# The first part's row maxima move from the attention's start into the scan's drain

## The chip, the cores and the metric

The kernel runs on the 8 cores of one Trainium2 chip. The program is the same on each; a core computes 256 of the 2048 rows of the output, interleaved in groups of 16 rows out of each 128. The first layer is computed by every core for all 2048 rows, the second one for its own rows only. No core exchanges data with another. The metric is the device time of the slowest core, in microseconds (us).

## The reference

Two residual layers over x of shape (1, 2048, 256), each with a layer norm, an attention part and a feed-forward part:

```python
xn = _layernorm(x)
x = x + mamba2(xn, W_in, conv_w, ...) + einsum('btd,rde->bte', xn, factors) / sqrt(8) + bias
xn = _layernorm(x)
x = x + attention(xn, Wq, Wk, Wv, Wo) + mixture(xn, w_router, w_gate, w_up, w_down, w_sh_*)
```

The first layer's mixer is a chunked selective scan (8 heads of 64, state 64). The second layer's attention has 16 heads of 16 in 4 groups, with rotary positions and a causal softmax; its mixture has 16 experts, 4 of them per row, and a shared one. What the change touches is the softmax: `att = einsum('bthgd,bshd->bhgts', qg, k) / sqrt(16)`, masked, and its row maxima.

## The kernel before

There are two phases, one program block each, and no engine starts the second one before all engines have ended the first. `mixer_phase` walks over the 16 row tiles of 128 rows (NC = 16) in steps c = 0 to 18; each step has three places at which TensorE takes work from a ring of two PSUM banks. The last three steps (16, 17, 18) are the drain: the scan has ended, and what is left is the last tiles' projections and transpositions, and the fills of the first half of the stacked keys (`ka`, `kd`) and queries (`qa`, `qd`) of the attention, which TensorE transposes and ScalarE or VectorE copies to `s.kT`, `s.qT`. The last three ring entries are the transposition of row tile 15 (`tr2`), its keys and values (`kv`) and the second projection of the own rows (`qp`); `qp` needs `own_low(1)` of VectorE, which needs ScalarE's copy of `tr2`. Each engine's queue is in program order.

`own_phase` computes the attention for the core's own rows in 8 parts: 4 key groups times 2 halves of the rows. A part of the first half has 6 chunks of scores (widths 256, 512, 512, 256, 512, 512), one of the second half 14. For each chunk TensorE computes scores into a PSUM bank (`maximum`, line 1620, with a mask product on line 1623 on the diagonal) and VectorE takes their maximum over the row (`part_maximum`, line 1892). Behind the last chunk of a part `row_maximum` (lines 1897 to 1903) makes the negative row maximum in two parts, TensorE turns it into two rows of the query operand (`shifts`, line 1631), ScalarE copies these (line 1775), and only then can the part's scores proper (`scores`, line 1642) be computed, so that ScalarE's exponential (line 1782) needs no further shift. Then come products with the values (line 1659).

The order of TensorE's queue is written out: first nine chunks (0 to 8, those of part 0 and half of part 1), with 12 dummy products and `shifts(0)` behind chunk 7 and 8 dummy products behind chunk 8 (`keep_warm`, line 1585); then a loop over units n, in which each unit of scores is followed by one or two chunks of later parts, by values of unit n - 2, and from n = 2 on by two fills a time of the second half's keys and queries (`late`, lines 124, 137 and 116), and later by the experts' products. Before the first of these fills stand 6 more dummy products (`LATE_WARM`). The fills need the stacked keys of the last rows: GpSimd rotates them (lines 167 to 178), ScalarE rounds them (line 182), GpSimd takes the rest (line 188), and ScalarE (line 1808) and VectorE (line 1944) each copy a half. VectorE does its copy behind the maxima of parts 0 and 1. SyncE issues the first three experts' weights and the output weights at the start of the phase (lines 1532, 1533).

PSUM has 8 banks. In the first phase they are named B_CB, B_XTR, B_SEG, B_YD, B_YO, B_ST (0 to 5) and the ring (6, 7); in the second B_S (0, 1), B_MAX (2, 3), B_PV 4, B_MISC 5, B_GU 6, B_DOWN 7. The first eight chunks use banks 2, 3, 6 and 7 in turn.

Of the kernel before, what the change touches and what calls it, by code (L numbers as in the profile page):

```python
# [192 lines left out]
                                s.key_pj[:, b % 2, :, KW:KV].rearrange("p t (g d) -> p t g d", g=HKV), ACT.Copy)  # L193


NC = T // P
START_WARM = (6, 5, 5)

# [8 lines left out]
def wait(eng, sem, n):  # L207

    if n > 0:
        eng.wait_ge(sem, n)  # L210
# [12 lines left out]
for g in range(HKV):  # L223
# [4 lines left out]
OWN_ROWS = {(NC - 1, 1): [0, 1, 2, 3], (NC - 1, 2): [4, 5, 6], (NC - 1, 3): [7], (NC, 1): [8, 9], (NC, 2): [10], (NC, 3): [11, 12],  # L228
            (NC + 1, 1): [13], (NC + 1, 3): [14], (NC + 2, 1): [15]}
OWN_BANKS = (B_SEG, B_ST)  # L230


def tr2_ahead(c):
# [50 lines left out]
def mixer_phase(nc, a, s):  # L284

    ctx = ExitStack()
    with ctx:
# [155 lines left out]
        def _(pool):  # L443
# [31 lines left out]

            nc.gpsimd.memset(s.fixed[:, 0, :], 1.0)
            nc.gpsimd.memset(s.fixed[:, 1, :], 0.0)
            nc.gpsimd.memset(s.values[:, :, :, DH:DH + 1], 1.0)
            nc.gpsimd.memset(s.values[:, :, :, DH + 1:OW], 0.0).then_inc(values_set, 1)
            pool.wait_ge(masks_set, 11)  # L480
# [296 lines left out]
        def _(dve):  # L777
# [180 lines left out]
            def own_low(half):  # L958

                dve.wait_ge(ring_act, taken_by_act("tr2", (half + 1) * NT // OT - 1, 0))  # L960
                here = slice(half * P, (half + 1) * P)
                nc.vector.tensor_tensor(s.xo_lo[:, :, here], xo_raw[:, :, here], s.xo_hi[:, :, here].bitcast(F32), ALU.subtract).then_inc(own_lo, 1)

            def fills(c, place):

                for kind, b, n in slots(c, place):
                    if kind in ("kd", "qd"):
                        dve.wait_ge(ring_mm, SLOT[kind, b, n] + 1)
                        bank = bank_of((kind, b, n))
                        dst, src = key_place(s.kT[0], bank, n) if kind == "kd" else query_place(s.qT[0], bank, n)  # L970
                        nc.vector.tensor_copy(dst, src).then_inc(ring_dve, 1)
# [60 lines left out]
            for c in range(LAST_STEP):  # L1032
# [50 lines left out]
                if 0 <= c - 2 < NC:  # L1083
                    second_norm(c - 2)
                fills(c, 2)
                if ahead and j == 0:
                    convolve(b, [0, 1])
                if ahead and j == 1:
# [32 lines left out]
                    own_low(0)  # L1121
                if c == NC + 1:
                    own_low(1)
                if beyond and j == 2:
                    for q in range(HALVES):
                        low_parts(b + 1, q)

        @block.tensor
        def _(pe):
# [145 lines left out]
            def own_rows(tiles):  # L1275

                for t in tiles:
# [6 lines left out]
                    if j == KEYS // P - 1:  # L1284
                        i.then_inc(own_mm, 1)

            pe.wait_ge(s.ident_ready, 1)
            pe.wait_ge(masks_set, 11)
            first = block_slots(0)
# [30 lines left out]
            for c in range(LAST_STEP):  # L1320
                if c < NC:
                    chunk_back(c)
                if 0 <= c - 1 < NC:
                    y_transposed(c - 1)
                for slot in slots(c, 1):
                    ring(slot)
                own_rows(OWN_ROWS.get((c, 1), []))
                if c + 1 < NC:
                    chunk_front(c + 1)
                if c + 2 < NC:  # L1330
                    segments(c + 2, 0)
                for slot in slots(c, 2):
                    ring(slot)
                own_rows(OWN_ROWS.get((c, 2), []))
                if 0 <= c - 1 < NC:
                    projected(c - 1)
                own_rows(OWN_ROWS.get((c, 3), []))
                if c + 2 < NC:
                    segments(c + 2, 1)
                for slot in slots(c, 3):  # L1340
                    ring(slot)

# [32 lines left out]
B_S, B_MAX, B_PV, B_MISC, B_GU, B_DOWN = 0, 2, 4, 5, 6, 7  # L1375


EARLY = 8
MAX_BANKS = [(B_MAX, B_MAX + 1, B_GU, B_DOWN)[u % 4] if u < EARLY else B_MAX + u % 2 for u in range(NCHUNK)]


SHIFT_WARM, FIRST_WARM = 12, 8
LATE_WARM = 6

RAWS = 3
# [34 lines left out]
def chunks_before(n):  # L1420

    return min(NCHUNK, n + 9 + min(8, max(n, 0) // 2))
# [42 lines left out]
def own_phase(nc, a, s, out):  # L1465

    ctx = ExitStack()
    with ctx:
        def sb(name, shape, dt=F32):
            return ctx.enter_context(nc.sbuf_tensor(name, shape, dt))  # L1470

        def sem(name):
            return ctx.enter_context(nc.semaphore(name))
# [5 lines left out]
        pjq, att = s.pjq, sb("att", [P, OT, D])  # L1479
        q_rot, q_parts = sb("own_rot", [P, H, DH]), [sb(f"own_r{n}", [P, H, DH // 2]) for n in range(4)]  # L1480
        qst, kst = sb("qst", [P, H, SROWS]), sb("kst", [P, KEYS // P, HKV, 2, 2 * DH])
        part_max, top = sb("part_max", [P, 2, SPH, 4]), sb("row_max", [P, SPH])
        shift = sb("shift", [P, 2, SPH, 2])
        probs = sb("probs", [P, PRING, BANK])
        o_heads = sb("o_heads", [P, 2, P])
        rden = sb("rden", [P, GQ])
# [9 lines left out]

        w_in, wo_in, stored = [sem(f"ex_in_{e}") for e in range(RAWS)], sem("w_o_in"), sem("stored")

        late_mm, max_mm, shift_mm, score_mm, pv_mm, fin_mm, aT_mm, wo_mm, gu_mm, down_mm = (sem(n) for n in (
            "late_mm", "max_mm", "shift_mm", "score_mm", "pv_mm", "fin_mm", "aT_mm", "w_o_mm",  # L1500
            "gate_up_mm", "down_mm"))

        late_act, values_ready, key_hi_ready, k_stacked_act, q_hi_ready, shift_out, prob_ready, o_out, wo_hi_ready, aT_hi_ready, w_hi_ready, \
# [4 lines left out]
        late_dve, maxima_set, k_stacked_dve, dve_rope, q_lo_ready, max_out, top_ready, shift_hi, shift_ready, rden_ready, \  # L1508
            fin_out, aT_lo_ready, wo_added, gated_ready, h_lo_ready, x_added, route_step, route_shift, comb_ready, up_ready, passed = (
                sem(n) for n in (  # L1510
                    "late_dve", "maxima_set", "k_stacked_dve", "dve_rope", "q_lo_ready", "max_out", "top_ready",
                    "shift_hi", "shift_ready", "rden_ready", "fin_out", "aT_lo_ready", "w_o_added", "gated_ready", "h_lo_ready", "x_added",
                    "route_step", "route_shift", "comb_ready", "act_up_ready", "own_passed"))

        cand_set, key_step, key_lo_ready, pool_rope, wo_lo_ready, w_lo_ready = (sem(n) for n in (
# [65 lines left out]
        def _(pe):  # L1581
# [26 lines left out]

            def maximum(u):

                p, sp, first, w = CHUNKS[u]
                g, h = PARTS_OF[p]
                last = first + w == (sp + 1) * SPAN
# [5 lines left out]
                bank = MAX_BANKS[u]  # L1619
                i = nc.tensor.matmul(psum[:, bank, 0:w], qT[h][0:SROWS + 2, g, sp % SPH * P:(sp % SPH + 1) * P],  # L1620
                                     kT[first // KEYS][0:SROWS + 2, g, first % KEYS:first % KEYS + w], start=True, stop=not last)
                if last:
                    i = nc.tensor.matmul(psum[:, bank, w - SPAN:w], s.ident_b[:], s.mask_q[:], start=False, stop=True)  # L1623
                i.then_inc(max_mm, 1)

            def shifts(p):

# [75 lines left out]
                    i = mm3(nc, psum[:, B_WO, t * D:(t + 1) * D], aT_hi[:, tok], aT_lo[:, tok], wo_hi[:, k, :], wo_lo[:, k, :], k == 0, k == KD - 1)  # L1703
                i.then_inc(wo_mm, 1)

            for u in range(chunks_before(0)):
                maximum(u)
                if u == LAST_CHUNK[0] + 2:
                    keep_warm(SHIFT_WARM, psum[:, B_S + 1, :])
                    shifts(0)  # L1710
            keep_warm(FIRST_WARM, psum[:, B_S + 1, :])
            for n in range(NSLOT):
                if n < NUNIT:
                    scores(n)
# [122 lines left out]

        @block.vector
        def _(dve):
            nc.vector.memset(part_max[:], NEG).then_inc(maxima_set, 1)  # L1840

            def query_first():

# [43 lines left out]
            def part_maximum(u):  # L1887
                p, sp, first, w = CHUNKS[u]
                dve.wait_ge(max_mm, u + 1)
                if p and u == LAST_CHUNK[p - 1] + 1:  # L1890
                    wait(dve, top_ready, p - 1)
                nc.vector.tensor_reduce(part_max[:, p % 2, sp % SPH, first // BANK:first // BANK + 1], psum[:, MAX_BANKS[u], 0:w], AX, ALU.max).then_inc(max_out, 1)  # L1892

            def row_maximum(p):
                dve.wait_ge(max_out, LAST_CHUNK[p] + 1)
                wait(dve, shift_ready, p)
                nc.vector.tensor_reduce(top[:], part_max[:, p % 2], AX, ALU.max).then_inc(top_ready, 1)
                dve.wait_ge(top_ready, p + 1)
                wait(dve, shift_mm, p - 1)
                hi, lo = (shift[:, p % 2, :, n] for n in range(2))  # L1900
                nc.vector.tensor_scalar(hi.bitcast(F32R), top[:], -1.0, None, ALU.mult).then_inc(shift_hi, 1)
                dve.wait_ge(shift_hi, p + 1)
                nc.vector.scalar_tensor_tensor(lo, top[:], -1.0, hi, ALU.mult, ALU.subtract).then_inc(shift_ready, 1)

            def maxima(first, last):
                for u in range(first, last):
                    part_maximum(u)
                    if u in LAST_CHUNK.values():
                        row_maximum(CHUNKS[u][0])

            def finish(p):
                g, h = PARTS_OF[p]
# [16 lines left out]
                nc.vector.tensor_tensor(x_own[:, t, :], psum[:, B_WO, t * D:(t + 1) * D], x_own[:, t, :], ALU.add).then_inc(wo_added, 1)  # L1929


            dve.wait_ge(maxima_set, 1)
            maxima(0, chunks_before(0))
            for n in range(NSLOT):
                for e in experts_at(n - 2):
                    dve.wait_ge(tanh_ready, e + 1)
# [44 lines left out]
def program(nc, a, out):  # L1981
    with ExitStack() as ctx:
# [3 lines left out]
        def sem(name):  # L1986
            return ctx.enter_context(nc.semaphore(name))
# [23 lines left out]
        s.wq_hi, s.wq_lo = sb("wq_hi", [P, KD, OWNP], F32R), sb("wq_lo", [P, KD, OWNP], F32R)  # L2011
        s.psum = ctx.enter_context(nc.psum_tensor("psum", [P, 8, BANK], F32))
        s.ident_ready = sem("ident_ready")
        mixer_phase(nc, a, s)
        own_phase(nc, a, s, out)

# [85 lines left out]
```

## Time and profile before

| | |
|---|---|
| median of 3 runs | 478.01 us (477.67 to 520.13) |
| the profiled execution | 475.27 us, its span on the slowest core 473.5 us |
| spans of the cores | 470.2 to 473.5 us |
| TensorE busy | 444.9 us, 94% of the span |
| VectorE, ScalarE, GpSimd busy | 69%, 47%, 43% |

The span runs from the first to the last instruction of a core. A busy TensorE need not be at its peak: matmuls are pipelined, and a matmul that waits counts as busy in part. The granted clock is given as a share of 2.4 GHz, so that 0.50 is 1.2 GHz. In a timeline, what stands in brackets is the idle time of the engine before the instruction and what ended it. L287 is the end of a block.

### The profile page before, as it was taken

The numbers are of one execution on the slowest core, as the hardware profiler recorded it, in microseconds if no ns is written. First come the engines' busy times: TensorE is split into PE (matmuls) and PEld (weight loads), VectorE is DVE, ScalarE is ACT, GpSimd is POOL, SyncE is SP. The second block draws the span as 40 slices with busy tenths as digits, with TensorE's granted clock in tenths as the row PEclk, the third lists the DMA queues.
The fourth block names the chain that finished last, engine by engine and source line by source line (L and its number), as shares of the span: only waits on it lengthen the run. The fifth ranks groups of instructions, "written<-read, shape, count | busy, mean of one in ns | idle before, by whom it ended". The sixth has DMA issues, their size and how long they took to land. (4 is left out here: it accounts for less than half of the span.)

```text
span 473.5 us, 8950 instructions; the slowest of 8 cores (470.2 to 473.5 us)
## 1 busy us (share of the span) xinstructions
PE 444.9 (94%) x3216; PEld 322.5 (68%) x3216; DVE 325.9 (69%) x673; ACT 224.6 (47%) x474; POOL 201.9 (43%) x238
## 2 busy tenths in 40 slices
PE   5899899789999899997999989999999999999996
PEld 2755677567777677775777777665677767676774
DVE  3696878996779977879586753368666666666433
ACT  2257344256345482451753332335455555555553
POOL 6230424654334635373375653133234454444420
PEclk9799999999999999998999999989999999999998
DMA  8910000000000000000000000042112222222000
GB/s 213 287 62 14 1 1 1 1 2 0 1 0 2 1 1 1 0 2 0 1 1 2 0 2 0 1 123 67 36 36 68 68 68 69 69 68 71 31 2 24
DMA packets 7789, 16.54 MB, mean 35 GB/s; under 512 B 1217, under 2 KB 4162, under 8 KB 7618
## 3 DMA queue, kind: packets, MB, share of 16 engines
q1 hardware_dynamic: 7600, 15.93, 11.2%
q8 instruction: 27, 0.44, 0.4%
q14 instruction: 16, 0.13, 0.1%
q10 hardware_dynamic: 146, 0.03, 0.1%
HBM read 15.70 MB, written 0.26 MB: 34 GB/s over the span
## 5 line engine op out<-in xcount | busy, mean ns | idle before, releaser
L1892 DVE TENSOR_REDUCE part_max<-psum 128x1 f32<-128x512 f32 (+1 forms) x80 | 49.2, 633 | 30.1 <-PE psum L1620 22.9
L1782 ACT ACTIVATE probs<-psum 128x512 f32<-128x512 f32 (+1 forms) x80 | 44.3, 554 | 47.6 <-PE psum L1645 27.4
L517 POOL TENSOR_TENSOR zs<-yv,zs 128x512 f32<-128x512 f32 x16 | 21.8, 1364 | 97.7 <-DVE yv L929 95.0
L1555 POOL TENSOR_TENSOR ex_lo<-ex_raw,ex_hi 128x768 fp32r<-128x768 f32 x22 | 40.9, 1860 | 47.1 <-ACT ex_hi L1754 47.1
L829 DVE SCALAR_TENSOR_TENSOR conv<-pre,small,conv 128x512 f32<-128x512 f32 x60 | 51.0, 906 | 0.2
L507 POOL TENSOR_TENSOR scan<-scan,decay 128x512 f32<-128x512 f32 x16 | 26.5, 1658 | 32.1 <-DVE scan L910 32.0
L102 PE MATMUL psum<-stage 128*128 128x512 f32 (+1 forms) x80 | 34.7, 434 | 3.4 <-DVE stage L805 3.1
L682 ACT ACTIVATE yT<-psum 128x512 f32<-128x512 f32 x16 | 9.5, 596 | 55.6 <-PE psum L1264 55.6
L1659 PE MATMUL psum<-probs,values 128*32 128x128 f32 (+3 forms) x768 | 35.0, 256 | 0.0
L1572 POOL TENSOR_TENSOR h_lo<-gated,h_hi 128x256 fp32r<-128x256 f32 x22 | 16.2, 735 | 38.2 <-ACT h_hi L1830 38.2
L103 PE MATMUL psum<-stage 128*128 128x512 f32 (+1 forms) x80 | 31.9, 399 | 0.0
L677 ACT ACTIVATE scan<-psum 128x512 f32<-128x512 f32 x32 | 19.2, 599 | 26.7 <-PE psum L1223 26.6
L104 PE MATMUL psum<-stage 128*128 128x512 f32 (+1 forms) x80 | 31.7, 396 | 0.0
L1272 PE MATMUL psum<-wo,yT 128*128 128x256 f32 x128 | 30.5, 381 | 0.0
L1254 PE MATMUL psum<-scan 128*128 128x64 f32 x256 | 30.3, 272 | 0.0
L1254 PEld LDWEIGHTS psum<-scan 128*128 128x128 f32 x256 | 29.9, 192 | 0.0
L102 PE MATMUL psum<-xo_hi,ex_hi 128*128 128x256 f32 x88 | 29.1, 331 | 0.0
L1659 PEld LDWEIGHTS psum<-probs,values 128*32 128x32 f32 x768 | 16.2, 108 | 15.9 <-issue 12.8
L1272 PEld LDWEIGHTS psum<-wo,yT 128*128 128x128 f32 x128 | 23.7, 190 | 3.1
L1967 DVE SCALAR_TENSOR_TENSOR xn<-psum,comb,xn 128x256 f32<-128x256 f32 x44 | 19.1, 476 | 9.5 <-PE psum L104 9.5
L104 PE MATMUL psum<-xo_hi,ex_lo 128*128 128x256 f32 x88 | 24.6, 280 | 0.0
L103 PE MATMUL psum<-xo_lo,ex_hi 128*128 128x256 f32 x88 | 24.6, 279 | 0.0
(285 smaller groups left out, 1204.1 us busy)
## 6 DMA issues: line engine op xcount, KB each, us to landing
ex_raw<-in_experts SPq DMA_DIRECT2D x22, 384.0 KB, 3.2
scan<-in_factors SPq DMA_DIRECT2D x1, 2048.0 KB, 16.2
x<-in_u SPq DMA_DIRECT2D x3, 512.0 KB, 18.6
xc<-in_w_xbc SPq DMA_DIRECT2D x1, 640.0 KB, 9.3
zs<-in_w_zdt SPq DMA_DIRECT2D x1, 520.0 KB, 6.9
x<-in_u SPq DMA_DIRECT2D x2, 256.0 KB, 4.4
wo<-in_w_out SPq DMA_DIRECT2D x1, 512.0 KB, 20.3
k_parts<-in_w_own SPq DMA_DIRECT2D x1, 274.0 KB, 6.2
```

The lines of the kernel that those rows point to most:

```text
L102: nc.tensor.matmul(out, w_hi, m_hi, start=first, stop=False)
L103: nc.tensor.matmul(out, w_hi, m_lo, start=False, stop=False)
L104: return nc.tensor.matmul(out, w_lo, m_hi, start=False, stop=last)
L507: nc.gpsimd.tensor_tensor(heads_of(xw), heads_of(xdt), decay[:, b % 2, 1, heads_at(n)].unsqueeze(2).broadcast_to([P, NH, HD]), ALU.mult).t ...
L517: nc.gpsimd.tensor_tensor(zs[:, b % 2, j, :], yv[:, c % 2, :], zs[:, b % 2, j, :], ALU.mult).then_inc(y_ready, 1)
L829: nc.vector.scalar_tensor_tensor(conv[:, n, :], pre[:, n, w:w + BLK], conv_w[:, n, w:w + 1], conv[:, n, :], ALU.mult, ALU.add).then_inc(co ...
L1254: i = nc.tensor.matmul(psum[:, B_YD, here], lmat[:, c % 2, h * P:(h + 1) * P], xdt[:, here], start=False, stop=h == NH - 1)
L1272: i = nc.tensor.matmul(psum[:, B_CB, 0:D], yT[:, c % 2, k, :], wo[:, k, :], start=k == 0, stop=k == KI - 1)
L1555: nc.gpsimd.tensor_tensor(w_lo[:, e % WRING, :], w_raw[:, e % RAWS, :], w_hi[:, e % WRING, :].bitcast(F32), ALU.subtract).then_inc(w_lo_re ...
L1659: i = nc.tensor.matmul(psum[head * OW:(head + 1) * OW, B_PV, P - w // GQ:P], vst[:, g, j, :], pr[:, :, head, :], start=j == 0, stop=j == ( ...
L1782: nc.scalar.activation(probs[:, n % PRING, 0:w], psum[:, B_S + n % 2, 0:w], ACT.Exp, scale=float(DH) ** -0.5).then_inc(prob_ready, 1)
L1892: nc.vector.tensor_reduce(part_max[:, p % 2, sp % SPH, first // BANK:first // BANK + 1], psum[:, MAX_BANKS[u], 0:w], AX, ALU.max).then_inc ...
```

## The change

The six chunks of part 0 are computed in the drain, in step 17: 0 to 2 at its second place, 3 to 5 at its third, in the three banks that the scan has left (B_XTR, B_YD, B_YO). VectorE takes their maxima there, and the row maximum of part 0 at the end of step 18. The second phase begins with `shifts(0)` and chunks 6 to 8; the 12 and 8 dummy products are left out (the 6 before the late fills stay). Chunks 6 to 9 use banks 2, 3, 6 and 7. The functions for a chunk become functions of the module, and the tiles and semaphores for the maxima belong to both phases. The clearing of `part_max` moves from VectorE's start of the second phase to GpSimd's start of the first one.

```diff
+AHEAD = {(NC + 1, 2): range(0, 3), (NC + 1, 3): range(3, 6)}
...
             nc.gpsimd.memset(s.fixed[:, 1, :], 0.0)
+            nc.gpsimd.memset(s.part_max[:], NEG)
...
                 fills(c, 2)
+                for u in AHEAD.get((c, 2), []):
+                    if u == 0:
+                        dve.wait_ge(values_set, 1)
+                    part_maximum(nc, dve, s, u)
...
                     own_low(1)
+                for u in AHEAD.get((c, 3), []):
+                    part_maximum(nc, dve, s, u)
+                if c == NC + 2:
+                    row_maximum(nc, dve, s, 0)
...
+            def maxima_ahead(chunks):
+
+                for u in chunks:
+                    if u == 0:
+                        pe.wait_ge(ring_act, taken_by_act("qa", 0, 0))
+                        pe.wait_ge(ring_dve, taken_by_dve("kd", 0, 1))
+                        pe.wait_ge(own_set, 1)
+                        pe.wait_ge(xdt_ready, NC)
+                    elif u == 1:
+                        pe.wait_ge(own_in, NC)
+                    elif u == 2:
+                        pe.wait_ge(yT_ready, NC)
+                    else:
+                        pe.wait_ge(s.max_out, chunks_left(u))
+                    part_scores(nc, s, s.kT, s.qT, u).then_inc(s.max_mm, 1)
...
                 own_rows(OWN_ROWS.get((c, 2), []))
+                maxima_ahead(AHEAD.get((c, 2), []))
...
                 for slot in slots(c, 3):
                     ring(slot)
+                maxima_ahead(AHEAD.get((c, 3), []))
...
-EARLY = 8
-MAX_BANKS = [(B_MAX, B_MAX + 1, B_GU, B_DOWN)[u % 4] if u < EARLY else B_MAX + u % 2 for u in range(NCHUNK)]
-
-
-SHIFT_WARM, FIRST_WARM = 12, 8
+AHEAD_BANKS = (B_XTR, B_YD, B_YO) * 2
+EARLY = len(AHEAD_BANKS) + 4
+MAX_BANKS = [*AHEAD_BANKS, B_MAX, B_MAX + 1, B_GU, B_DOWN, *(B_MAX + u % 2 for u in range(EARLY, NCHUNK))]
...
-            for u in range(chunks_before(0)):
+            shifts(0)
+            for u in range(len(AHEAD_BANKS), chunks_before(0)):
                 maximum(u)
-                if u == LAST_CHUNK[0] + 2:
-                    keep_warm(SHIFT_WARM, psum[:, B_S + 1, :])
-                    shifts(0)
-            keep_warm(FIRST_WARM, psum[:, B_S + 1, :])
...
-            nc.vector.memset(part_max[:], NEG).then_inc(maxima_set, 1)
...
-            dve.wait_ge(maxima_set, 1)
-            maxima(0, chunks_before(0))
+            maxima(len(AHEAD_BANKS), chunks_before(0))
```

## Rows read from the trace of the kernel before

**Rows 1.** Span and mean granted clock of cores 0 and 7.

```profile
core 0: 472.8 us, clock 0.983
...
core 7: 473.5 us, clock 0.982
```

**Rows 2.** Core 7, busy us (instructions) of PE, PEld, DVE, ACT, POOL; clock, DMA.

```profile
308.00:316.00 8.00, 7.90 (x44) 5.03 (x43) 5.22 (x12) 0.82 (x2) 2.51 (x7) 0.79 0.62 182
...
320.50:345.00 24.50, 24.50 (x248) 16.11 (x249) 19.20 (x50) 12.13 (x26) 7.12 (x4) 1.00 0.15 50
```

**Rows 3.** Timeline of TensorE on core 7: start us, length us, engine, line, operation.

```profile
304.21 0.27 PE L1179 MATMUL psum<-ident,xn 128*128 128x128 f32 x1
...
305.64 0.68 PE L1198 MATMUL psum<-pw,xn2T 128*128 128x128 f32 x4 [0.22 <-ACT xn2T L606]
...
307.84 0.36 PE L1620 MATMUL psum<-stage 66*128 66x256 f32 x1 [0.74 <-PEq L287]
...
308.93 1.09 PE L1620 MATMUL psum<-stage 66*128 66x512 f32 x2
...
313.85 1.04 PE L1631 MATMUL psum<-ident,shift 128*2 128x128 f32 x8
...
315.97 0.47 PE L1642 MATMUL psum<-stage 66*128 66x512 f32 x1
...
320.47 0.60 PE L124 MATMUL psum<-ident,kst 128*64 128x128 f32 x4 [0.64 <-DVE kst L1944]
```

**Rows 4.** Timeline of VectorE on core 7.

```profile
303.78 0.69 DVE L971 CAST stage<-psum 66x512 fp32r<-66x512 f32 x1 [1.69 <-PE psum L116]
305.53 0.43 DVE L962 TENSOR_TENSOR xo_lo<-xo_raw,xo_hi 128x256 fp32r<-128x256 f32 x1 [1.06 <-ACT xn2T L606]
...
308.44 3.15 DVE L1892 TENSOR_REDUCE part_max<-psum 128x1 f32<-128x256 f32 x6 [0.47 <-PE psum L1623]
311.62 0.17 DVE L1897 TENSOR_REDUCE row_max<-part_max 128x4 f32<-128x16 f32 x1
...
312.03 0.16 DVE L1903 SCALAR_TENSOR_TENSOR shift<-row_max,shift 128x4 f32<-128x4 f32 x1
...
319.37 0.96 DVE L1944 COPY kst<-k_parts 128x1024 f32<-128x1024 f32 x1
```

**Rows 5.** Timeline of ScalarE on core 7.

```profile
305.10 0.39 ACT L606 ACTIVATE xn2T<-psum 128x256 f32<-128x256 f32 x1
...
307.13 0.40 ACT L638 ACTIVATE own_pj<-psum 128x274 f32<-128x274 f32 x1 [0.50 <-PE psum L104]
...
314.92 0.59 ACT L1775 ACTIVATE stage<-psum 2x512 fp32r<-2x512 f32 x1 [6.68 <-PE psum L1631]
...
318.36 1.06 ACT L1808 ACTIVATE kst<-k_parts 128x1024 f32<-128x1024 f32 x1 [0.42 <-POOL k_parts L188]
```

**Rows 6.** Core 0, busy time by stretch, columns as in rows 2.

```profile
308.00:316.00 8.00, 7.20 (x48) 4.91 (x48) 5.36 (x13) 1.53 (x4) 2.70 (x7) 1.00 0.55 182
```

**Rows 7.** Timeline of TensorE on core 0.

```profile
308.70 0.36 PE L1620 MATMUL psum<-stage 66*128 66x256 f32 x1 [0.74 <-PEq L287]
...
315.28 0.48 PE L1642 MATMUL psum<-stage 66*128 66x512 f32 x1
...
319.78 0.60 PE L124 MATMUL psum<-ident,kst 128*64 128x128 f32 x4 [0.64 <-DVE kst L1944]
```

**Rows 8.** Timeline of GpSimd on core 7, last step of the key rotation.

```profile
310.01 0.45 POOL L178 TENSOR_TENSOR key_rot<-rope_parts 128x128 f32<-128x128 f32 x1
```

**Rows 9.** Timeline of GpSimd on core 7 at the start.

```profile
7.38 0.20 POOL L463 TENSOR_TENSOR rstd<-mv,eps 128x4 f32<-128x4 f32 x1 [0.65 <-DVE mv L791]
```

**Rows 10.** Core 7, busy time by stretch; the last two columns are DMA share and GB/s.

```profile
314.50:315.00 0.50, 0.50 (x5) 0.27 (x2) 0.00 (x0) 0.08 (x1) 0.00 (x0) 1.00 0.29 111
```

**Rows 11.** Core 7, busy time by stretch at the start, granted clock third from the end.

```profile
16.00:20.00 4.00, 4.00 (x19) 3.71 (x20) 2.25 (x7) 0.23 (x1) 0.12 (x1) 0.57 0.97 337
20.00:24.00 4.00, 4.00 (x12) 3.11 (x11) 3.51 (x16) 1.44 (x3) 0.00 (x0) 0.57 0.79 190
```

More of the change, by code:

```diff
@@ L193, in block_values, with part_scores, part_maximum, row_maximum @@
                                 s.key_pj[:, b % 2, :, KW:KV].rearrange("p t (g d) -> p t g d", g=HKV), ACT.Copy)
+def part_scores(nc, s, kT, qT, u):
+    p, sp, first, w = CHUNKS[u]
+    g, h = PARTS_OF[p]
+    last = first + w == (sp + 1) * SPAN
+    bank = MAX_BANKS[u]
+    i = nc.tensor.matmul(s.psum[:, bank, 0:w], qT[h][0:SROWS + 2, g, sp % SPH * P:(sp % SPH + 1) * P],
+                         kT[first // KEYS][0:SROWS + 2, g, first % KEYS:first % KEYS + w], start=True, stop=not last)
+    if last:
+        i = nc.tensor.matmul(s.psum[:, bank, w - SPAN:w], s.ident_b[:], s.mask_q[:], start=False, stop=True)
+    return i
+def part_maximum(nc, dve, s, u):
+    p, sp, first, w = CHUNKS[u]
+    dve.wait_ge(s.max_mm, u + 1)
+    if p and u == LAST_CHUNK[p - 1] + 1:
+        wait(dve, s.top_ready, p - 1)
+    nc.vector.tensor_reduce(s.part_max[:, p % 2, sp % SPH, first // BANK:first // BANK + 1], s.psum[:, MAX_BANKS[u], 0:w], AX, ALU.max).then_inc(s.max_out, 1)
+def row_maximum(nc, dve, s, p):
+    dve.wait_ge(s.max_out, LAST_CHUNK[p] + 1)
+    wait(dve, s.shift_ready, p)
+    nc.vector.tensor_reduce(s.top[:], s.part_max[:, p % 2], AX, ALU.max).then_inc(s.top_ready, 1)
+    dve.wait_ge(s.top_ready, p + 1)
+    wait(dve, s.shift_mm, p - 1)
+    hi, lo = (s.shift[:, p % 2, :, n] for n in range(2))
+    nc.vector.tensor_scalar(hi.bitcast(F32R), s.top[:], -1.0, None, ALU.mult).then_inc(s.shift_hi, 1)
+    dve.wait_ge(s.shift_hi, p + 1)
+    nc.vector.scalar_tensor_tensor(lo, s.top[:], -1.0, hi, ALU.mult, ALU.subtract).then_inc(s.shift_ready, 1)
 NC = T // P
@@ L1481, in own_phase @@
         qst, kst = sb("qst", [P, H, SROWS]), sb("kst", [P, KEYS // P, HKV, 2, 2 * DH])
-        part_max, top = sb("part_max", [P, 2, SPH, 4]), sb("row_max", [P, SPH])
-        shift = sb("shift", [P, 2, SPH, 2])
+        shift, max_mm, max_out, shift_mm, shift_ready = s.shift, s.max_mm, s.max_out, s.shift_mm, s.shift_ready
         probs = sb("probs", [P, PRING, BANK])
@@ L1497, in own_phase @@
         w_in, wo_in, stored = [sem(f"ex_in_{e}") for e in range(RAWS)], sem("w_o_in"), sem("stored")
-        late_mm, max_mm, shift_mm, score_mm, pv_mm, fin_mm, aT_mm, wo_mm, gu_mm, down_mm = (sem(n) for n in (
-            "late_mm", "max_mm", "shift_mm", "score_mm", "pv_mm", "fin_mm", "aT_mm", "w_o_mm",
+        late_mm, score_mm, pv_mm, fin_mm, aT_mm, wo_mm, gu_mm, down_mm = (sem(n) for n in (
+            "late_mm", "score_mm", "pv_mm", "fin_mm", "aT_mm", "w_o_mm",
             "gate_up_mm", "down_mm"))
@@ L1506, in own_phase @@
                 "aT_hi_ready", "ex_hi_ready", "tanh_ready", "h_hi_ready", "route_exp"))
[L1508 removed]
+        late_dve, k_stacked_dve, dve_rope, q_lo_ready, rden_ready, \
             fin_out, aT_lo_ready, wo_added, gated_ready, h_lo_ready, x_added, route_step, route_shift, comb_ready, up_ready, passed = (
                 sem(n) for n in (
[L1511 to L1512 removed]
+                    "late_dve", "k_stacked_dve", "dve_rope", "q_lo_ready", "rden_ready", "fin_out", "aT_lo_ready", "w_o_added", "gated_ready", "h_lo_ready", "x_added",
                     "route_step", "route_shift", "comb_ready", "act_up_ready", "own_passed"))
@@ L1609, in maximum @@
             def maximum(u):
-                p, sp, first, w = CHUNKS[u]
-                g, h = PARTS_OF[p]
-                last = first + w == (sp + 1) * SPAN
                 wait(pe, max_out, chunks_left(u))
@@ L1618, in maximum @@
                     pe.wait_ge(late_dve, late_taken(len(LATE), True))
[L1619 to L1624, printed above, removed]
+                part_scores(nc, s, kT, qT, u).then_inc(max_mm, 1)
             def shifts(p):
@@ L1885, in route @@
                 nc.vector.tensor_copy(comb[:, :, E:NE], sg[:].unsqueeze(2).broadcast_to([P, OT, ST])).then_inc(comb_ready, 1)
[L1887 to L1903, printed above, removed]
             def maxima(first, last):
                 for u in range(first, last):
-                    part_maximum(u)
+                    part_maximum(nc, dve, s, u)
                     if u in LAST_CHUNK.values():
-                        row_maximum(CHUNKS[u][0])
+                        row_maximum(nc, dve, s, CHUNKS[u][0])
             def finish(p):
@@ L2013, in program @@
         s.ident_ready = sem("ident_ready")
+        s.part_max, s.top, s.shift = sb("part_max", [P, 2, SPH, 4]), sb("row_max", [P, SPH]), sb("shift", [P, 2, SPH, 2])
+        s.max_mm, s.max_out, s.top_ready, s.shift_hi, s.shift_ready, s.shift_mm = (sem(n) for n in (
+            "max_mm", "max_out", "top_ready", "shift_hi", "shift_ready", "shift_mm"))
         mixer_phase(nc, a, s)
```

## The prediction

> **What bounds the kernel now.** I read the views in this order. First the spans of the cores [rows 1]: the program's time is that of its slowest core, here core 7 with 473.5 us, and core 0 is only 0.7 us shorter. Then the busy time by stretch [rows 2]: from 320.5 to 345 us TensorE is busy all the time (24.50 of 24.50 us). So whatever lets this dense stretch begin earlier should bring the end forward by the same amount. Before it, from 308 to 316 us, TensorE counts as busy as well, but at a granted clock of 0.79, and partly with products that nobody reads.
>
> Third, the timeline of TensorE across the seam of the two phases [rows 3]. The attention's first product starts at 307.84 us. The six score chunks of part 0 follow, but chunk 5 waits until VectorE has emptied its bank (two products in 1.09 us). Behind 12 dummy products stand the shift's products at 313.85, then 8 more dummies, and the first real scores start only at 315.97. The fills of the second half's keys start at 320.47, after an idle 0.64 us, released by VectorE's copy of the stacked keys. That is the second gate.
>
> Fourth, VectorE [rows 4]: it paces the seam. The six row maxima take 3.15 us back to back from 308.44, the three small steps from part maxima to shift run from 311.62 to 312.19, and the copy of the stacked keys that releases the fills starts only at 319.37, because parts 0 and 1 stand ahead of it in VectorE's queue. Fifth, ScalarE [rows 5]: it sits idle for 6.68 us until the shift's products are done, and then takes 0.59 us to write the shift rows.
>
> Core 0 shows the same seam at a clock of 1.00 [rows 6, 7]: it goes from its first product to the first scores in 315.28 - 308.70 = 6.58 us and to the key fills in 319.78 - 308.70 = 11.08 us. Core 7 needs 8.13 and 12.63 us. So one stretch at the low level, 1.2 GHz, costs a core about 1.55 us here.
>
> **The change, part by part.** *The six chunks in the drain, TensorE.* Chunks 0 to 3 took 308.93 - 307.84 = 1.09 us with no wait [rows 3]; chunks 4 and 5 are no larger than chunk 1, and I give them 0.36 us each (estimate: a third of those 1.09 us): together 1.8 us, which TensorE now spends between its last query fill and its last projection, where it has one hole of 0.22 us. The banks they need (the scan's transposed input, its diagonal and its offset output) were last read many products earlier, so none of those waits ends late.
>
> *The same chunks on VectorE.* Here the sum of the drain is made. VectorE ends its last query copy at 304.47 [rows 4]; three maxima, half of the 3.15 us, bring it to 306.05. The transposition of the last row tile starts behind chunks 0 to 2, some 0.85 us later than its 304.21 [rows 3], and so ScalarE's copy of it ends at 305.49 + 0.85 = 306.35 [rows 5]. The low half of the own rows waits for that copy and takes 0.43: 306.8. The maxima of chunks 3 to 5, the other 1.6 us: 308.4. Queued behind them on VectorE are the copy of the own rows, as large as that low half, 0.4: 308.8, and the row maximum with the two parts of the shift, 0.57: 309.4. TensorE's side is as long: ScalarE's last copy ended at 307.53, plus 1.8 us is 309.35. Before, the next phase's first product came 0.31 us after that last copy. So the second phase opens at 309.7 instead of 307.84: **1.85 us later**. Bounds: 1.6 us, if TensorE's work alone counts and the hole of 0.22 us swallows its part; 4.35 us, the whole of 307.84 to 312.19, if the chain runs as serially as it does now.
>
> *The seam's dummies, 12 and 8, and the wait for the row maxima.* They leave TensorE's queue. The shift's products now stand first: 1.04 us [rows 3], then 0.59 us on ScalarE [rows 5], and about 0.1 us for each handover. Chunks 6 to 8 fit beside ScalarE's copy. The first scores start 1.8 us after the opening, not 6.58 or 8.13 us.
>
> *The second gate, the key fills.* VectorE gets chunks 6 to 11 (same widths as 0 to 5, so 3.15 us). The first product of these follows 0.96 us of shift products (1.04 less the last one's drain), and VectorE followed the first chunk by 0.6 us (307.84 to 308.44). So the maxima end 0.96 + 0.6 + 3.15 = 4.7 us after the opening, the shift of part 1 at 5.3, the copy of the stacked keys (0.96 us) at 6.3, and the fills start at 6.4 us, before 11.08 (core 0) and 12.63 (core 7). ScalarE's half of the stacked keys ended at 318.36 + 1.06, which is 3.45 us behind the first scores [rows 3, 5], so now 5.25 us after the opening; GpSimd's rotation of the keys, which feeds it, was done 2.6 us after the opening [rows 8], before the first probabilities are. I cost both at nothing: VectorE's copy covers them, by 1 us.
>
> *The cleared tile.* The memset of the part maxima moves from VectorE to GpSimd's start, ahead of a step that sat idle for 0.65 us until VectorE's moments came [rows 9]. That hole hides it; without the hole it would cost its own length.
>
> *Sum.* A core with a clean clock before (core 0): 11.08 - 6.4 = 4.7 gained, 1.85 paid, **2.85 us net**. A core that had the low stretch before and doesn't after (core 7): 6.2 - 1.85 = 4.4 us. Core 0 would end at 472.8 - 2.85 = 469.95, core 7 at 469.1 [rows 1].
>
> *The clock.* This is the unknown. Today, with the dummies, core 7 still gets only 0.79 of its clock between 308 and 316 us [rows 2]; ahead of that TensorE had stood idle for 0.74 us at the seam [rows 3] and waited on VectorE's maxima. After the change it stands idle for about 1.1 us at the seam and again about 1 us before the fills, but no longer waits in the maxima. So I expect a low stretch on some cores again. From below, none: the slowest core ends at 470.0, a gain of 3.5 us. From above, a stretch of the same price on the latest core too: 471.5, a gain of 2.0. I take the case nearest to the rows, some cores with one stretch but not the latest: core 7 at 469.1 + 1.55 = 470.7, **a gain of 2.8 us**. The Trainium skill ("TensorE: Matmul & The Clock Gate", Part 1) says that half rate is the default, that activity lifts it and that idleness brings it back; by that rule the dummies are the part of the change that should have stayed. The trace agrees in direction only: the low stretch came behind an idle seam, but it came in spite of the dummies.
>
> **Rivals.** (1) *The time is lost again at the fills.* ScalarE splits the first expert's weights ahead of its share of the fills, and those weights are now asked for 1.85 us later. Their transfers, with the others of that issue, ran until about 315 us [rows 10], so until 316.9 in the worst case, while ScalarE reaches the split at 309.7 + 5.25 = 314.95. It would stand for 2 us, and the fills that follow would come up to 1.2 us less early (2 us less the 0.8 by which they are behind it anyway). Against it: the first of these transfers need not be the last to land. Gain 1.6 us: 476.4 as a median.
> (2) *The drain takes as long as the seam did*, 4.35 us, since TensorE and VectorE hand the three banks back and forth. Gain 4.7 - 4.35 = 0.35 us on core 0: 477.6. For it: chunk 5 waited for its bank before. Against it: other products stand between the two groups of three.
> (3) *The other side: the clock stays low for long.* With the dummies gone the attention starts on an idle TensorE, and the low level lasts. At the program's start it lasted through two slices of 4 us at 0.57 each [rows 11], 6.9 us of them at half rate, a price of 3.4 us. With that and one stretch like today's (1.55) the latest core ends at 469.95 + 5.0 = 474.9: 1.4 us slower, 479.4. It decides from 3.5 us of loss on, that is 7 us at half rate on core 0. Against it: once the work is dense the clock of core 7 is 1.00 [rows 2].
> (4) *More is gained*: the fills start earlier than reckoned and the clock is clean everywhere: 4.5 us, the gain of core 7 and a little, 473.5.
>
> **How the numbers follow.** The sum is made against the profiled execution, 475.27 us around a span of 473.5. That execution is 2.7 us below the median of the runs shown, 478.01 (the fastest of them took 477.67); I carry the difference over to the median: 478.0 - 2.8 = **475.2 us**. Chances: the forecast with its own range of 474.5 to 476.0 (gains of 3.5 to 2.0 us) 0.55; rival 1 0.15; rival 2 0.12; rival 3 0.06; rival 4 0.12. The range from 472.8 to 478.6 holds the forecast and rivals 1, 2 and 4, with 0.7 to 1 us at its ends for the scatter between executions. About 2%, 9.6 us, is what a measurement of this kernel can tell from no change; only several long low stretches together reach it, so within 2% gets 0.95, faster 0.02, slower 0.03.
>
> **What would show it.** The second phase's first product (the shift's) at about 309.7 us on core 7; VectorE's last step of the first phase at 309.4, as late as ScalarE's last copy; first scores 1.8 us and the first key fill 6.4 us after the opening; TensorE idle about 1 us before that fill, still released by the copy of the stacked keys; dense from there on. Wrong would be: an opening 3 us or more later (rival 2), the third key fill waiting for ScalarE's copy (rival 1), or a granted clock of about 0.5 for more than 4 us after the opening on the slowest core (rival 3).

## The result and the profile after

| | before | after |
|---|---|---|
| median of the runs compared first | 477.84 us | 471.35 us, ratio 0.9884 [0.9842, 0.9927] |
| three later measurements of the same two kernels | 476.35, 475.98, 476.47 us | 472.62, 472.27, 471.33 us, ratios 0.9921 [0.9897, 0.9946], 0.9902 [0.9872, 0.9932], 0.9902 [0.9873, 0.9932] |
| profiled execution | 475.27 us | 471.14 us, span 469.3 us |

Medians count every execution; ratios, intervals and ranges leave out those in which the cores of one die or both show a lower mean clock and the time is several per cent longer (520.13 us before and 513.5 us after among the first).

The forecast was 475.2 us with a range of 472.8 to 478.6. The kernel is faster than that: the first comparison shows a gain of 6.5 us, and by the three later ratios the gain is 3.8 to 4.7 us (0.8 to 1.0% of some 476 us), where 2.8 were forecast. It is under 2%, as the forecast had it.

The spans of the cores after, which answer to [rows 1]:

```profile
core 0: 466.3 us, clock 0.989
core 1: 469.3 us, clock 0.985
...
core 7: 468.0 us, clock 0.986
```

Busy time by stretch on core 1, one of the two slowest, with the columns of [rows 2]:

```profile
308.00:316.00 8.00, 6.26 (x46) 3.87 (x45) 5.99 (x16) 4.95 (x10) 4.72 (x12) 1.00 0.57 180
320.00:345.00 25.00, 25.00 (x265) 17.03 (x263) 17.16 (x47) 13.03 (x26) 6.70 (x5) 1.00 0.13 41
```

TensorE is now *less* busy across the seam (6.26 of 8 us, 7.90 on core 7 before) and yet has its full clock there, 1.00 against 0.79. From 320 us on the work is dense as before. TensorE's timeline on core 1 ([rows 3] before); L324 is now the end of the first block:

```profile
304.09 0.39 PE L202 MATMUL psum<-stage 66*128 66x256 f32 x1
...
309.88 1.03 PE L1685 MATMUL psum<-ident,shift 128*2 128x128 f32 x8 [1.15 <-PEq L324]
...
311.80 0.40 PE L1696 MATMUL psum<-stage 66*128 66x512 f32 x1
...
314.83 0.83 PE L1647 MATMUL psum<-mask_q,ident_b 128*128 128x256 bf16 x6
316.22 0.60 PE L124 MATMUL psum<-ident,kst 128*64 128x128 f32 x4 [0.56 <-DVE kst L1975]
```

The first chunk's scores (L202) start in the drain; the second phase opens with the shift (L1685) at 309.88, the first scores proper (L1696) come 1.92 us later, and the key fills (L124) 6.34 us after the opening. Before, that last distance was 11.08 us on core 0 and 12.63 us on core 7 [rows 3, 7]. VectorE on the same core ([rows 4]):

```profile
304.20 0.69 DVE L1009 CAST stage<-psum 66x512 fp32r<-66x512 f32 x1 [1.69 <-PE psum L116]
304.81 1.60 DVE L215 TENSOR_REDUCE part_max<-psum 128x1 f32<-128x256 f32 x3
306.79 0.42 DVE L1000 TENSOR_TENSOR xo_lo<-xo_raw,xo_hi 128x256 fp32r<-128x256 f32 x1 [0.38 <-ACT xn2T L644]
307.13 1.61 DVE L215 TENSOR_REDUCE part_max<-psum 128x1 f32<-128x256 f32 x3
308.67 0.41 DVE L1120 COPY xn<-psum 128x256 f32<-128x256 f32 x1
...
309.39 0.16 DVE L227 SCALAR_TENSOR_TENSOR shift<-row_max,shift 128x4 f32<-128x4 f32 x1
311.40 3.18 DVE L215 TENSOR_REDUCE part_max<-psum 128x1 f32<-128x256 f32 x6 [1.84 <-PE psum L205]
...
315.12 0.96 DVE L1975 COPY kst<-k_parts 128x1024 f32<-128x1024 f32 x1
...
316.20 1.89 DVE L1896 TENSOR_TENSOR own_r<-own_pj,own_sin 128x128 f32<-128x128 f32 x1
```

And ScalarE ([rows 5]):

```profile
308.77 0.40 ACT L676 ACTIVATE own_pj<-psum 128x274 f32<-128x274 f32 x1 [0.49 <-PE psum L104]
...
310.95 0.59 ACT L1826 ACTIVATE stage<-psum 2x512 fp32r<-2x512 f32 x1 [0.68 <-PE psum L1685]
...
314.12 1.06 ACT L1859 ACTIVATE kst<-k_parts 128x1024 f32<-128x1024 f32 x1 [0.42 <-POOL k_parts L188]
```

VectorE ends the first phase at 309.39 + 0.16 = 309.55, 0.38 us behind ScalarE's last copy, so the chain over the maxima, the own rows and the shift sets the opening. From the last query copy to the opening it is 309.88 - 304.20 = 5.68 us, against 307.84 - 303.78 = 4.06 us before: the drain costs 1.62 us. A core with a clean clock thus gains 11.08 - 6.34 - 1.62 = 3.1 us at the fills. It reaches the end: core 6 before and cores 5, 6 and 7 after spent equally long at the low level up to 464 us (10.2 us each), and their spans are 471.2 us before and 467.8 to 468.0 us after. ScalarE's half of the stacked keys ends 5.3 us after the opening, ahead of VectorE's.

What the kernel gains beyond these 3.1 us goes with the clock. From the opening to the fills, cores 1, 5 and 7 of the kernel before took 12.63 us and the other five 11.07 to 11.10. In four profiles of the kernel after all 32 cores took 6.31 to 6.35 us: none has a low clock there. The experiments below ask whether that is due to the change.

### The profile page after: what moved, and what is told of

Read it like the earlier page. It is cut to its first block and busy times, and to the rows that moved or that the text cites. A ratio compares the mean times of both kernels' runs of the same rounds, so it can differ in the third digit from the quotient of the medians.

```text
span 469.3 us, 8912 instructions; the slowest of 8 cores (466.3 to 469.3 us)
## 1 busy us (share of the span) xinstructions
PE 439.5 (94%) x3196; PEld 320.2 (68%) x3196; DVE 324.4 (69%) x672; ACT 224.7 (48%) x474; POOL 202.1 (43%) x239
## 5 line engine op out<-in xcount | busy, mean ns | idle before, releaser
L1617 POOL TENSOR_TENSOR ex_lo<-ex_raw,ex_hi 128x768 fp32r<-128x768 f32 x22 | 41.1, 1867 | 46.9 <-ACT ex_hi L1805 46.9
L102 PE MATMUL psum<-stage 128*128 128x512 f32 (+1 forms) x80 | 35.2, 440 | 4.4 <-DVE stage L843 4.1
L103 PE MATMUL psum<-stage 128*128 128x512 f32 (+1 forms) x80 | 32.1, 402 | 0.0
L104 PE MATMUL psum<-stage 128*128 128x512 f32 (+1 forms) x80 | 32.1, 401 | 0.0
```

The source lines that it names most:

```text
L102: nc.tensor.matmul(out, w_hi, m_hi, start=first, stop=False)
L103: nc.tensor.matmul(out, w_hi, m_lo, start=False, stop=False)
L104: return nc.tensor.matmul(out, w_lo, m_hi, start=False, stop=last)
L1617: nc.gpsimd.tensor_tensor(w_lo[:, e % WRING, :], w_raw[:, e % RAWS, :], w_hi[:, e % WRING, :].bitcast(F32), ALU.subtract).then_inc(w_lo_re ...
```

## The experiments

Where the edit stands in the kernel before or after, the name says so (b, a). Ratios are to the kernel before, measured beside it.

**The kernel before once more (b_again).** No edit.

> The kernel before, unchanged, for a second look at the clock. Theory 1 (the extra gain is clock: in nearly every execution of before some of the slowest cores have a stretch at 1.2 GHz behind the seam, after the change none has): between 2 and 5 of the 8 cores show about 3.4 us at the low level between 308 and 316 us, not all the same cores as in the first profile, and the slowest core of the profile is one of these. Theory 2 (the extra gain is no clock, the first profile of before was simply a short execution): the clock at the seam does not tell the slowest cores from the others. Both: ratio 1.000 within 0.003.

476.77 us, ratio 1.001 [0.9989, 1.003]. Over the 28 executions of the kernel before that it is compared with the times ran from 474.5 to 478.2 us. Again three of eight cores took 12.6 us from opening to fills, 0, 4 and 7 this time and 1, 5 and 7 in the first profile; the slowest, core 7 with 475.2 us, was one of them. But core 6, with none at the seam, is as long as cores 0 and 4 (473.9 us; 473.9 and 473.8): low stretches in the scan and at the start weigh alike. Up to 464 us cores 0, 4 and 6 were at the low level for 17 us in all, core 7 for 20 us, core 2 for 7 us (span 470.2 us). So which core gets how many low stretches changes with the execution, and the program's time is the worst of eight draws.

The six low cores of the two profiles also show where the clock falls at the seam: 2.3 us after the opening on each, while the chunks follow VectorE's maxima. On core 7 of the first profile that is at 310.1 us; its first dummy product starts only at 311.39 us, too late to prevent it.

**The seam's dummies alone taken out of the kernel before (b_nodummy).**

```diff
-SHIFT_WARM, FIRST_WARM = 12, 8
+SHIFT_WARM, FIRST_WARM = 0, 0
```

> Before without the 12 and the 8 dummy products at the seam, the maxima staying where they were. Theory 1 (the maxima's move makes the gain, the dummies cost little where they stand): the first scores start 6.1 to 6.2 us after the opening on a clean core instead of 6.58, the time falls by 0.3 to 0.8 us, and the low stretch is still there on some cores. Theory 3 (the dummies in the queue are the cost): 2 us or more are gained. Theory 4 (the clock gate: the dummies hold the clock): low stretches on more cores than before, time 0.5 to 1.5 us longer than before.

478.65 us, ratio 1.0034 [1.0017, 1.0052]: slower. All eight cores fall to the low level, for 10.2 to 13.7 us each. Core 0 by stretch, then two lines of its TensorE:

```profile
310.00:314.00 4.00, 3.47 (x14) 1.98 (x14) 3.06 (x7) 0.54 (x2) 2.70 (x7) 0.85 0.58 167
314.00:318.00 4.00, 3.33 (x12) 1.45 (x12) 2.14 (x7) 0.59 (x1) 0.00 (x0) 0.50 0.50 193
318.00:322.00 4.00, 4.00 (x21) 2.33 (x20) 2.48 (x8) 3.35 (x6) 2.01 (x4) 0.50 0.00 0
```

```profile
311.51 1.09 PE L1620 MATMUL psum<-stage 66*128 66x512 f32 x2
...
314.84 1.87 PE L1631 MATMUL psum<-ident,shift 128*2 128x128 f32 x8 [0.68 <-DVE shift L1903]
```

TensorE counts as busy for 3.3 to 4 of every 4 us and still falls to half its clock. The fall lies inside the first stretch (0.85), where two chunk products took 1.09 us because they waited for VectorE to empty banks, and before the idle 0.68 us ahead of the shift. In the old order the dummies paid for themselves.

**The maxima moved, the seam's dummies kept (a_dummies).**

```diff
+            keep_warm(12, psum[:, B_S + 1, :])
             shifts(0)
             for u in range(len(AHEAD_BANKS), chunks_before(0)):
                 maximum(u)
+            keep_warm(8, psum[:, B_S + 1, :])
```

> After with the dummies put back: 12 ahead of the first shift's products, 8 ahead of the first scores. Theory 1: the 12 delay the shift by 1.45 us and the 8 the scores by up to 0.8; the key fills follow the maxima, so they come 1.4 to 1.6 us later; the clock stays at 1.00 on all cores as without them, and the time is 1.4 to 2.0 us longer than after, about 472.8 to 473.3. Theory 3: 3 us or more longer than after, so that most of the gain is gone. Theory 4: not longer than after, since the clock is held better.

475.42 us, ratio 0.9977 [0.996, 0.9994], and no low stretch at the seam. TensorE on core 6:

```profile
312.28 1.47 PE L1647 MATMUL psum<-mask_q,ident_b 128*128 128x256 bf16 x12 [1.16 <-PEq L324]
313.68 1.03 PE L1685 MATMUL psum<-ident,shift 128*2 128x128 f32 x8
...
315.59 1.05 PE L1647 MATMUL psum<-mask_q,ident_b 128*128 128x256 bf16 x8
316.39 0.48 PE L1696 MATMUL psum<-stage 66*128 66x512 f32 x1
...
320.90 0.60 PE L124 MATMUL psum<-ident,kst 128*64 128x128 f32 x4 [0.64 <-DVE kst L1977]
```

The fills start 8.62 us after the opening, 2.3 us later than without the dummies, more than the first 12 alone cost, since the maxima that VectorE owes before its copy stand behind the other 8 too. In the new order the clock held without them, so that they protect nothing that these runs show and are delay: 475.42 against 472.62 us. Of the two parts of the change neither is worth much alone (+0.3% and -0.2%), both together -0.8 to -1.2%.

**The kernel after once more (a_again, a_third, a_fourth).** No edit.

> The changed kernel, unchanged, for a second look at the clock and a narrower interval. Theory 1: at most 1 of the 8 cores shows a granted clock under 1.00 between 308 and 320 us, opening to key fills 6.3 us again, ratio to before 0.985 to 0.990. Theory 2: as many low stretches as in before.

> The changed kernel unchanged, on the same chip as the run beside it. Theory 1: no low stretch between 308 and 325 us on at least 7 of 8 cores; one or two around 94 and 220 us on most cores; ratio to before 0.990 to 0.994.

> The kernel after unchanged, as the yardstick of this call. If the gain is that of the two calls before, its ratio to the kernel before is 0.990 to 0.992 (471.5 to 472.6 us), and no core shows the low clock between 308 and 335 us, while six or more of eight do so near 94 and 220 us.

472.62, 472.27 and 471.33 us, in the table above. None of their 24 cores has a low stretch at the seam. In a_fourth seven of eight cores fall to 1.2 GHz near 94 or 220 us, in the scan.

**The old order with its 12 dummies where TensorE waits (b_spread).** Three stand behind each of chunks 2 to 5, none ahead of the shift.

```diff
-SHIFT_WARM, FIRST_WARM = 12, 8
+SHIFT_WARM, FIRST_WARM = 0, 8
...
+                if 2 <= u <= 5:
+                    keep_warm(3, psum[:, B_S + 1, :])
```

> Before with its 12 first dummies moved: 3 behind each of the chunks 2, 3, 4 and 5, none ahead of the shift. VectorE's chain is the same. Theory 1a (the fall of the clock comes from TensorE waiting on VectorE between the chunks): with that filled the seam keeps 1.00 on nearly all cores, first scores 6.3 to 6.6 us after the opening on every core, the time 1 to 1.5 us under before. Theory 1b (it comes from the idle seam and the products ahead of it): 2 to 4 of 8 cores fall as before, and without dummies ahead of the shift they stay low longer; time as before or up to 1 us longer.

474.73 us, ratio 0.9983 [0.9968, 0.9999]; none of eight cores is low at the seam. The fills of core 7 start 320.19 - 309.16 = 11.03 us after the opening, as in the old order on a clean core. Against three of eight in each of the two profiles of the kernel before, this points to the waits between the chunks as what brings the clock down in the old order. The idle 0.74 us at the opening is the same in all three. Only one profile shows the seam, but the twelve times agree: the longest is 475.74 us, and 12 of 21 of the kernel before lie above it. The clean clock without the earlier fills gives only a small part of the gain.

**The six dummies that stayed (a_nolate).**

```diff
-LATE_WARM = 6
+LATE_WARM = 0
```

> After without the last 6 dummy products ahead of the late key fills. On a clean clock they end 0.6 us ahead of the fills, which wait for VectorE, so leaving them out gains nothing. Theory 1 (what holds the clock is that TensorE no longer waits long): TensorE is then idle 1.2 to 1.4 us there, no low stretch at the seam on more than 2 of 8 cores, time within 0.5 us of after. Theory 4 (the remaining dummies hold the clock): low stretches of 3.4 us or more between 314 and 325 us on most cores, time 1 to 2 us longer than after.

475.28 us, ratio 0.9994 [0.9975, 1.0012]: no gain is left to be measured. Seven of eight cores fall, for 3.4 to 13.7 us. Core 1, first by stretch, then the fills in TensorE's timeline:

```profile
314.00:318.00 4.00, 3.00 (x17) 1.68 (x17) 3.50 (x5) 2.38 (x5) 2.27 (x2) 0.56 0.14 38
318.00:322.00 4.00, 4.00 (x22) 2.03 (x21) 1.97 (x3) 0.49 (x1) 0.00 (x0) 0.50 0.21 80
```

```profile
315.00 1.03 PE L124 MATMUL psum<-ident,kst 128*64 128x128 f32 x4 [1.31 <-DVE kst L1975]
```

The fills start just as early, 6.32 us after the opening, but four of them take 1.03 us instead of 0.60. The 0.83 us of dummies in a hole that is there anyway delay nothing, and without them the gain is lost.

**The second gate (a_stack_mid, a_stack_act).** In the first, VectorE copies the stacked keys ahead of the last maximum of part 1; in the second, the copy of the own rows goes from VectorE's tail of the drain to ScalarE as well.

```diff
-                maxima(chunks_before(n), chunks_before(n + 1))
+                maxima(chunks_before(n), chunks_before(n + 1) - (n == 1))
...
+                    maxima(chunks_before(2) - 1, chunks_before(2))
```

The second adds, with VectorE's copy of the second half left out:

```diff
+                    if slot == ("qp", 0, 1):
+                        act.wait_ge(own_mm, 2)
+                        nc.scalar.activation(s.x_own[:, 1, :], psum[:, OWN_BANKS[1], 0:D], ACT.Copy).then_inc(own_out, 1)
```

> After with VectorE's copy of the stacked keys taken ahead of the last maximum of part 1 instead of behind it and behind the row maximum. Theory 1 (the first key fill is released by that copy, and from there on TensorE is dense, so the time follows it): fills 5.5 to 5.7 us after the opening instead of 6.34, no idle ahead of them, time 0.6 to 0.9 us under after. Rival (the next wait behind it takes the gain: ScalarE's half of the keys or the bank of chunk 13): fills as early, but under 0.3 us gained.

> The same, and the copy of the second half of the own rows goes from VectorE's tail in the drain to ScalarE, between the last keys and the second projection, where ScalarE is idle for 0.5 us. Theory 1 (VectorE's tail sets the opening, 0.38 us behind ScalarE): the opening comes 0.3 us earlier against the last query fill, 0.9 to 1.2 us under after in all. Rival (ScalarE becomes the last one and the opening stays): as the version without this, within 0.2 us.

471.84 us, 0.9927 [0.9907, 0.9947], and 471.35 us, 0.9926 [0.9905, 0.9947]: both as the kernel after. In the first, core 4 fills 5.6 us after its opening with no idle time, but TensorE stands idle at a later chunk. TensorE, then VectorE, then GpSimd of that core:

```profile
319.29 0.50 PE L202 MATMUL psum<-stage 66*128 66x512 f32 x1 [0.78 <-DVE part_max L215]
```

```profile
316.43 1.74 DVE L227 SCALAR_TENSOR_TENSOR shift<-row_max,shift 128x4 f32<-128x4 f32 x1
```

```profile
316.34 1.81 POOL L1617 TENSOR_TENSOR ex_lo<-ex_raw,ex_hi 128x768 fp32r<-128x768 f32 x1
```

The idle time moved by some 3 us and grew from 0.56 to 0.78 us. A step of VectorE that takes 0.16 us elsewhere took 1.74 us; the kernel after loses as much a few steps later (L1896, 1.89 us), so that VectorE reaches its next maximum 8.57 us after the opening here and 8.46 us there. The earlier fills are lost again at that point. In the second the seam itself is 0.2 us shorter (an idle of 0.96 instead of 1.15), too little to be measured.

**The waits in the scan filled (a_warm_scan, b_warm_scan).** The same edit in the kernel after and in the kernel before:

```diff
             def y_transposed(c):
+                if c in (1, 9):
+                    keep_warm(10, B_XTR)
                 pe.wait_ge(y_ready, c + 1)
```

> The kernel after, with ten dummy products of 512 columns each (about 2.1 us at the full clock) put ahead of the transposes of chunks 1 and 9 of the mixer's scan, into the bank of the chunk's transposed input, which nobody reads at that point. There TensorE stands idle for 2.7 us (from 92.9 to 95.6 us) and 3.2 us (from 218.9 to 222.0 us) in the kernel after, waiting for VectorE. Theory (what decides the program's time run by run is how many stretches of about 3.4 us each core spends at 1.2 GHz, and the waits of TensorE on VectorE bring them on, here as at the seam): the stretches near 94 and 220 us vanish on nearly all cores, and the time falls to 1.5 to 3.5 us under the kernel after of this call. Rival: the clock is clean there, but VectorE sets the scan's pace, so the time stays within 0.7 us of the kernel after; or the clock falls all the same, and nothing changes.

> The kernel before with the same twice ten dummy products ahead of the transposes of the scan's chunks 1 and 9, the seam as it was. Theory (the low-clock stretches of the scan and of the seam add up core by core, and the time is that of the worst core): the stretches near 94 and 220 us vanish, those at the seam stay on about 3 of 8 cores, and the time falls by 2 to 3.5 us, as it did in the kernel after (468.74 against 471.33), to 472.2 to 473.7 us; the gap to the kernel after with the same dummies stays 3.5 to 5 us, the 3.1 us of the shorter seam and a part of a low stretch there. Rival: the spread of the kernel before comes from its seam alone, and the slowest core is set there whatever the scan does: under 1 us of gain.

Core 1 of the kernel after (a_fourth), TensorE at the two waits, and the clock around them:

```profile
92.11 0.63 PE L1310 MATMUL psum<-ident,zs 128*128 128x128 f32 x4 [2.71 <-DVE yv L963]
...
219.42 0.79 PE L1310 MATMUL psum<-ident,zs 128*128 128x128 f32 x4 [3.17 <-DVE yv L963]
```

```profile
92.00:98.00 6.00, 5.89 (x23) 4.43 (x24) 5.31 (x8) 2.29 (x4) 4.67 (x6) 0.72 0.00 1
...
218.00:224.00 6.00, 4.58 (x19) 3.71 (x19) 4.65 (x9) 1.68 (x3) 3.52 (x5) 0.72 0.00 0
```

The same of a_warm_scan:

```profile
90.25 2.33 PE L1257 MATMUL psum<-never,ident_b 128*128 128x512 bf16 x10
93.03 0.63 PE L1312 MATMUL psum<-ident,zs 128*128 128x128 f32 x4 [0.45 <-DVE yv L963]
```

```profile
90.00:96.00 6.00, 5.55 (x30) 3.31 (x29) 5.60 (x9) 1.51 (x3) 2.63 (x3) 1.00 0.00 1
...
216.00:222.00 6.00, 5.09 (x28) 3.19 (x28) 5.56 (x10) 1.06 (x2) 1.79 (x2) 1.00 0.00 0
```

a_warm_scan takes **468.74 us, ratio 0.9846 [0.982, 0.9871]**, 2.6 us under the kernel after measured beside it (471.33): the fastest version of all. No core is low in the scan, and the five runs compared lie within 0.9 us of each other (468.53 to 469.43; 471.02 to 473.12 for the kernel after). b_warm_scan takes 473.08 us, ratio 0.9941 [0.992, 0.9962], 2.9 us under the kernel before. Its scan is clean on all cores as well, and cores 1 and 5 are still low at the seam (12.69 us from opening to fills). With the scan out of the draw, the change is worth 473.08 - 468.74 = 4.3 us, though the two were not measured side by side.

## Why the prediction missed

**The path went as forecast, but for the clock.** Opening: VectorE's tail sets it, 1.62 us later for 1.85. First scores: 1.92 us after the opening for 1.8. Fills: 6.34 us after it for 6.4, still released by VectorE's copy of the stacked keys, after an idle 0.56 us for 1. The clean net gain is 3.1 us for 2.85.

**What failed first: the clock term.** The forecast expected "a low stretch on some cores again" and charged core 7 with 1.55 us, which turned its gain of 4.4 us into 2.8. No core of 32 has a low stretch at the seam. The step named two sources, the idle seam and the waits on VectorE's maxima, saw the second one go, and still let idle time decide (1.15 us at the seam and 0.56 before the fills, forecast as 1.1 and 1). The runs point to the second, during which the profile calls TensorE busy: the low cores fell in it, ahead of any dummy (b_again), with these waits filled no core fell in the old order (b_spread), and the seam's idle time is longer after the change, 1.15 against 0.74 us, without a fall. The change takes the first six of these chunks into the drain, between other products, and the six late dummies fill the one hole that would still have brought the clock down (a_nolate). With no low stretch the forecast's own working gives a gain of 3.5 us, where core 0 is the slowest, and 4.4 us on core 7; 3.8 to 4.7 us were measured.

**What failed second: the anchor.** The gain was subtracted from 478.01, the median of three runs, by carrying over the 2.7 us by which the profiled execution was faster. The later runs show it as scatter between executions: five later medians of the kernel before are 475.9 to 476.5 us, some 1.9 us under the number used. 476.1 - 3.5 = 472.6 us is what the same sum would then have said, or 471.7 with core 7's 4.4; 471.3 to 472.6 us were measured. The anchor, 1.9 us, is the larger of the two misses.

**The rule on the dummies.** The Trainium skill ("TensorE: Matmul & The Clock Gate", Part 1) has the clock at half rate by default, released by activity and lost in idleness. The runs agree for the six late dummies and the scan's two waits (a_nolate, a_warm_scan). What the forecast drew from it, that the seam's 20 dummies should have stayed, did not come true: in the new order the clock held at 1.00 without them, and with them the kernel took 2.8 us more (a_dummies). Which hole needed filling could be read from the granted clock alone.

**The rivals.** Rival 1 did not occur: ScalarE's half of the keys was done 0.9 us before VectorE's. Rival 2 did not either: the drain took 1.62 us more, not 4.35. Rival 3, the low clock, is what a_nolate shows, so it was one constant away; even so the time only came back to that of the kernel before, not 1.4 us above it. Rival 4 (4.5 us, fills earlier than reckoned and a clean clock everywhere) comes near the gain that was measured, but half by luck: the seam's clock was clean, the fills were no earlier than reckoned, and with its anchor it still lay 2 us above the first median.

**What stays open.** Why a given core falls in one execution and not in the next was not found. The gain of the first comparison, 6.5 us, is larger than all later ones; its before ran near the upper end of the later executions, and three times a kernel are too few to say more. Nor do the profiles show the slow tail of b_warm_scan: its profiled execution (471.42 us) was its fastest, and its median lies 1.7 us higher.

## What to carry to other kernels

An edit to dummy products can't be priced apart from the waits beside them: the same 20 were worth 0.3% in one order and cost 0.6% in the other, so read the granted clock core by core before and after the place, and count as a hole every stretch in which TensorE follows another engine, even where it shows as busy. Fill only holes that exist anyway, with work that fits into them, and look for such holes in the whole kernel: twice ten dummies in the scan gave 2.6 us, more than half of what the change itself gave. With eight cores the time is the worst of eight, so take the level from many runs, not from three.

## What was not expected of the hardware

The waits of 2.7 and 3.2 us in the scan, at the same two chunks, cost the kernel after about 2.6 us through the clock: with the dummies the release by VectorE comes no earlier (93.03 - 90.25 = 2.78 us after TensorE comes to the wait, 2.71 without them), so what follows at 1.2 GHz is not hidden behind VectorE.

Small steps of VectorE between tiles in SBUF stood still while GpSimd split an expert's weights (L1617): 1.74 us instead of 0.16 in a_stack_mid, and L1896 with 1.89 us in the kernel after, where a_stack_mid shows 0.28 for it. Both ended within 0.2 us of GpSimd's step (318.17 and 318.15 us in a_stack_mid), which had begun 0.09 and 0.22 us before them. The Trainium skill ("SBUF — State Buffer", Who interferes with whom) says that a VectorE operation with two inputs in SBUF contends with a GpSimd operation that reads SBUF, over ports that one of them locks for itself; the rows agree.
